# Experts' bias rows joined to the transposed input by DMA, and the stack copies moved from VectorE to ScalarE

**Profile.** One profiled execution on the slowest core, in us unless ns is written; L12 is line 12 of the kernel. 1 busy time (PEld: TensorE's weight loads), 2 busy tenths in 40 slices (PEclk: granted clock), 3 DMA queues, 4 the chain that ended last, 5 costly groups with the idle time before them and its releaser, 6 DMA issues.

```text
span 577.9 us, 19315 instructions
## 1 busy us (share of the span) xinstructions
PE 530.9 (92%) x5838; PEld 418.0 (72%) x5838; DVE 496.6 (86%) x2467; ACT 400.7 (69%) x814; POOL 289.5 (50%) x427
## 2 busy tenths in 40 slices
PE   5618999999999999999999999999999999999994
PEld 2605777778777777787878777787778777787773
DVE  5486999998898899898898889898898889898864
ACT  0236777677777777777778777777777787777761
POOL 2105454555555455555656455555656455555642
PEclk9967999999999999999999999999999999999999
DMA  3110222322112222221122222222122222221110
GB/s 97 44 36 12 45 49 56 57 47 57 33 40 45 54 54 54 45 54 42 36 48 46 54 54 54 45 54 45 36 46 46 54 54 54 45 54 39 31 34 19
DMA packets 88359, 27.12 MB, mean 47 GB/s; under 512 B 69495, under 2 KB 88333, under 8 KB 88334
## 3 DMA queue, kind: packets, MB, share of 16 engines
q1 hardware_dynamic: 88334, 26.81, 22.3%
HBM read 5.83 MB, written 4.19 MB: 17 GB/s over the span
## 4 chain that ended last, share of the span: by engine, by line
PE 51%; DVE 27%; issue 13%; DVEq 1%; POOL 1%; ACT 0%; POOLq 0%; ACTq 0%
PE ps_o L1319 13%; PE ps_z L1289 7%; DVE scrap L649 4%; PE ps_h L1212 4%; PE ps_s L1270 3%; PE ps_h L1213 3%; PE ps_h L1214 3%; PE ps_a L1248 3%; PE ps_o L1328 3%; DVE acc L768 2%; PE ps_h L1306 2%; DVE rope_qk L614 2%; PE ps_a L1256 2%; DVE acc L761 2%; PE ps_a L1249 2%
## 5 line engine op out<-in xcount | busy, mean ns | idle before, releaser
L1069 POOL TENSOR_SCALAR_AFFINE_SELECT probs<-probs 128x512 f32<-128x512 f32 x256 | 164.8, 649 | 159.4 <-ACT probs L983 156.6
L983 ACT ACTIVATE probs<-ps_s 128x768 f32<-128x768 f32 x256 | 193.5, 810 | 13.2 <-PE ps_s L1273 13.2
L1319 PE MATMUL ps_o<-w_sb,hid_t 128*128 128x128 f32 x1024 | 145.0, 285 | 0.0
L1319 PEld LDWEIGHTS ps_o<-w_sb,hid_t 128*128 128x128 f32 x1024 | 126.3, 191 | 18.0 <-issue 12.3
L990 ACT ACTIVATE hid_t<-ps_h 128x512 f32<-128x512 f32 x128 | 76.1, 595 | 58.5 <-PE ps_h L1306 55.1
L1289 PE MATMUL ps_z<-probs,vz 128*32 128x256 f32 (+1 forms) x2048 | 103.1, 330 | 0.1
L1289 PEld LDWEIGHTS ps_z<-probs,vz 128*32 128x32 f32 x2048 | 55.3, 109 | 42.3 <-POOL probs L1069 11.3
L1212 PE MATMUL ps_h<-xt_h,w_h 128*128 128x256 f32 x256 | 82.5, 322 | 0.1
L768 DVE SCALAR_TENSOR_TENSOR acc<-ps_o,scale_e,acc 128x128 f32<-128x128 f32 x192 | 58.1, 344 | 16.8 <-PE ps_o L1319 14.2
L1214 PE MATMUL ps_h<-xt_h,w_l 128*128 128x256 f32 x256 | 72.3, 283 | 0.0
L1213 PE MATMUL ps_h<-xt_l,w_h 128*128 128x256 f32 x256 | 71.8, 280 | 0.0
(11 more groups left out here) (169 smaller groups left out, 1070.0 us busy)
## 6 DMA issues: line engine op xcount, KB each, us to landing
x_in<-in_L_attn_x SPq DMA_DIRECT2D x32, 128.0 KB, 2.1
out<-y SPq DMA_DIRECT2D x32, 128.0 KB, 1.8
qk_t<-stack SPq DMA_TRANSPOSE x64, 3.2
w_raw<-in_L_ffn_w SPq DMA_DIRECT2D x1, 512.0 KB, 4.2
w_sb<-in_L_ffn_w SPq DMA_DIRECT2D x1, 512.0 KB, 3.8
b_raw<-in_L_ffn_ln_b SPq DMA_DIRECT2D x12, 1.0 KB
consts<-in_constants SPq DMA_DIRECT2D x1, 136.0 KB, 2.7
consts<-in_constants SPq DMA_DIRECT2D x1, 90.0 KB, 2.4
```

What stands on the lines that cost most here:

```text
L983: a.activation(probs[g % 2][:, heads, :], ps_s[:, heads, 0:3 * 128], ACT.Square, scale=1.0 / DH).then_inc(s_probs.sem, 1)
L1069: g_.affine_select(out=diagonal, in_=diagonal, compare_op=ALU.is_ge, fill=0.0, base=0, pattern=[[0, 2], [0, 2], [1, 128]], channel_multipl ...
L1319: last = t_.matmul(ps_o[:, t * D:(t + 1) * D], hid_t[e % 2][:, at:at + 128], w2_sb[:, e * CH + c, :], start=(c == 0), stop=(c == CH - 1))
```

**Old kernel.**

| what | value |
|---|---|
| time, median of 3 | 580.35 us (578.73 to 580.82) |
| profiled execution, its time and span | 579.63 us, 577.9 us |
| busy over the span: PE, DVE, ACT, POOL | 530.9, 496.6, 400.7, 289.5 us |
| busy from 60 to 300 us: PE, DVE, ACT, POOL | 232.06, 217.82, 178.24, 128.03 us of 240 |
| granted TensorE clock from 60 to 300 us | 1.00 |
| mean DMA share from 60 to 300 us | 0.23 |
| chain of waits by engine | PE 51%, DVE 27%, issue 13% |

**Reference program.**

```python
xn = layernorm(x)                                # x: 32 x 256 x 128
q, k, v = split16(xn @ Wq.T + bq), ...           # 16 heads of 8
q, k = rope(rmsnorm(q, norm_w)), rope(rmsnorm(k, norm_w))
pattern = square(q @ k.T / 8) * causal
attn = xn + (pattern @ v) @ Wo.T
g = softmax(layernorm(xn, rn_g, rn_b) @ router_w.T)
w, idx = top2(g);  w = w / (sum(w) + 1e-8)
hid = relu(layernorm(xn @ w1, ln_g, ln_b))       # 4 experts, 256 hidden
ffn = sum over the two chosen of w * (hid @ w2)
out = x + attn + layernorm(ffn, on_g, on_b)
```

**Patch.** The fourth matmul goes. DMA copies `xt_h` and `xt_l` four times over, one copy for each expert, into `xe_h` and `xe_l`, and two further transfers put the four deviations' high and low halves into the last row of each copy; `ln_b` is loaded into the last row of `w1_g`. ScalarE writes both high slots of the stacks in four activations and copies the low halves into their second slots. VectorE loses three kinds of copies (k, q, and a third set of deviations), and the steps of all engines are put in another order.

```diff
+            load(loaded_b, w1_g[D - 1:D].rearrange("p e h -> p (e h)"), ln_b.rearrange("e h -> (e h)").unsqueeze(0))
...
+            def copy_x(n, p):
+                sp.wait_ge(s_xt_h.sem, s_xt_h.at(n, 1))
...
+                copies = [128, EXPERTS, SEQ]
+                sp.dma_start(xe_h[p][:].bitcast(F32), xt_h[p][:].bitcast(F32).unsqueeze(1).to_broadcast(copies)).then_inc(x_copied[p].sem, 16)
+                sp.wait_ge(s_xt_l.sem, s_xt_l.at(n, 1))
+                sp.nop(nofuse=True)
+                sp.dma_start(xe_l[p][:].bitcast(F32), xt_l[p][:].bitcast(F32).unsqueeze(1).to_broadcast(copies)).then_inc(x_copied[p].sem, 16)
+
+            def place_std(j, p):
+                sp.wait_ge(x_copied[p].sem, x_copied[p].at(j - p, 32))
+                sp.nop(nofuse=True)
+                sp.wait_ge(s_std_t.sem, s_std_t.at(j, 1))
+                sp.nop(nofuse=True)
+                for k, xe in enumerate((xe_h, xe_l)):
+                    sp.dma_start(xe[p][D - 1:D, :, :].bitcast(F32),
+                                 std_t[p][k * EXPERTS:(k + 1) * EXPERTS, :].bitcast(F32)).then_inc(std_placed[p].sem, 16)
...
             def batch(j, p):
                 n, q = j + 1, 1 - p
+                if exists(j):
+                    place_std(j, p)
+                if exists(n):
+                    copy_x(n, q)
...
-            def stack_k(n):
...
-            def stack_q(n):
...
-                    v.tensor_copy(std_cols[:, :, 64:64 + EXPERTS], std_high).then_inc(s_std_cols.sem, 1)
...
-                a.activation(stack[:].rearrange("p t k h s d -> p (t k h) s d")[:, :, 0, :],
-                             rope_qk[:].rearrange("p (h d) -> p h d", d=DH), ACT.Copy).then_inc(s_high.sem, 1)
+                halves = rope_qk[:].rearrange("p (t k h d) -> p t k h d", t=NT, k=2, d=DH)
+                for k, slots in enumerate((slice(0, 4, 3), slice(0, 3, 2))):
+                    for t in range(NT):
+                        last = a.activation(stack[:, t, k, :, slots, :],
+                                            halves[:, t, k].unsqueeze(2).to_broadcast([128, HEADS, 2, DH]), ACT.Copy)
+                last.then_inc(s_high.sem, 1)
+
+            def copy_low(n):
+                act.wait_ge(s_low.sem, s_low.at(n, 1))
+                for k in range(2):
+                    last = a.activation(stack[:, :, k, :, 2 + k, :], stack[:, :, k, :, 1, :], ACT.Copy)
+                last.then_inc(s_stack.sem, 1)
...
             def hidden(j, p, e):
 
                 if e == 0:
-                    pe.wait_ge(s_std_t.sem, s_std_t.at(j, 1))
+                    pe.wait_ge(std_placed[p].sem, std_placed[p].at(j - p, 32))
...
-                    three_passes(dst, (w1_h[:, cols], w1_l[:, cols]), (xt_h[p][:], xt_l[p][:]), stop=False)
-                    last = t_.matmul(dst, b_rows[:, cols], std_t[p][:], start=False, stop=True)
+                    last = three_passes(dst, (w1_h[:, cols], w1_l[:, cols]), (xe_h[p][:, e, :], xe_l[p][:, e, :]))
...
                     weigh_values(j, p, 0)
+                    scores(j, p, 2)
                     hidden(j, p, 1)
-                    scores(j, p, 2)
+                    weigh_values(j, p, 1)
                     expert_out(j, p, 0)
+                    scores(j, p, 3)
+                    weigh_values(j, p, 2)
                     hidden(j, p, 2)
-                    weigh_values(j, p, 1)
-                    scores(j, p, 3)
                     expert_out(j, p, 1)
                     hidden(j, p, 3)
-                    weigh_values(j, p, 2)
                     weigh_values(j, p, 3)
```

More of the change, by code:

```diff
@@ L116, in build @@
         ones_row = sb("ones_row", [1, 128])
-        b_raw = sb("b_raw", [128, EXPERTS, HID])
         w2_sb = sb("w2_sb", [128, EXPERTS * CH, D])
@@ L136, in build @@
         gram_l = sb("gram_l", [128, EXPERTS * D], F32R)
-        b_rows = sb("b_rows", [128, EXPERTS * HID], F32R)
         cos_t = sb("cos_t", [128, NT, DH])
@@ L149, in build @@
         qk_t = [sb(f"qk_t{p}", [128, 2 * NG, SEQ], F16) for p in range(2)]
-        std_t = [sb(f"std_t{p}", [128, SEQ], F32R) for p in range(2)]
+        std_t = [sb(f"std_t{p}", [2 * EXPERTS, SEQ], F32R) for p in range(2)]
+        xe_h = [sb(f"xe_h{p}", [128, EXPERTS, SEQ], F32R) for p in range(2)]
+        xe_l = [sb(f"xe_l{p}", [128, EXPERTS, SEQ], F32R) for p in range(2)]
         rq_t = [sb(f"rq_t{p}", [128, SEQ]) for p in range(2)]
@@ L177, in build @@
         std = sb("std", [128, NV])
-        std_cols = sb("std_cols", [128, NT, 96])
+        std_cols = sb("std_cols", [128, NT, 2 * EXPERTS])
         lg2 = sb("lg2", [128, NT, EXPERTS])
@@ L216, in build @@
         loaded_ln = signal("loaded_ln", 16)
-        loaded_b = signal("loaded_b", 16 * 3 * EXPERTS)
+        loaded_b = signal("loaded_b", 16)
         loaded_out = signal("loaded_out", 16 * 2)
@@ L226, in build @@
         v_chain = signal("v_chain", 1)
-        b_zeroed = signal("b_zeroed", 1)
         vz_zeroed = signal("vz_zeroed", 1)
@@ L250, in build @@
         w1_done = signal("w1_done", 1)
-        b_high = signal("b_high", 1)
-        b_done = signal("b_done", 1)
         ident16_done = signal("ident16_done", 1)
@@ L276, in build @@
         s_low = signal("s_low", 1)
-        s_stack = signal("s_stack", 2)
+        s_stack = signal("s_stack", 1)
         stack_turned = [signal(f"stack_turned{p}", NT * 16 // 2) for p in range(2)]
@@ L286, in build @@
         s_std = signal("s_std", 1)
-        s_std_cols = signal("s_std_cols", 3)
+        s_std_cols = signal("s_std_cols", 2)
         s_std_ps = signal("s_std_ps", 1)
         s_std_t = signal("s_std_t", 2)
+        x_copied = [signal(f"x_copied{p}", 2 * 16 // 2) for p in range(2)]
+        std_placed = [signal(f"std_placed{p}", 2 * 16 // 2) for p in range(2)]
         s_lg = signal("s_lg", 4)
@@ L359, in _ @@
             load(x_loaded[1], x_in[1][:], x_v[:, NT:2 * NT, :])
[L360 to L364, removed]
+            sp.wait_ge(w1_scaled.sem, 1)
+            load(loaded_b, w1_g[D - 1:D].rearrange("p e h -> p (e h)"), ln_b.rearrange("e h -> (e h)").unsqueeze(0))
             sp.wait_ge(on_b_zeroed.sem, 1)
@@ L369, in _ @@
             load(loaded_out, on_g_all[:], on_g.partition_broadcast(128))
+            def copy_x(n, p):
+                sp.wait_ge(s_xt_h.sem, s_xt_h.at(n, 1))
+                sp.nop(nofuse=True)
+                if s_hid.due(n - 2, NG):
+                    sp.wait_ge(s_hid.sem, s_hid.at(n - 2, NG))
+                    sp.nop(nofuse=True)
[6 more added lines that the diff above has]
+                sp.wait_ge(x_copied[p].sem, x_copied[p].at(j - p, 32))
+                sp.nop(nofuse=True)
+                sp.wait_ge(s_std_t.sem, s_std_t.at(j, 1))
+                sp.nop(nofuse=True)
+                for k, xe in enumerate((xe_h, xe_l)):
+                    sp.dma_start(xe[p][D - 1:D, :, :].bitcast(F32),
+                                 std_t[p][k * EXPERTS:(k + 1) * EXPERTS, :].bitcast(F32)).then_inc(std_placed[p].sem, 16)
             def turn_stacks(n, p):
-                sp.wait_ge(s_stack.sem, s_stack.at(n, 2))
+                sp.wait_ge(s_stack.sem, s_stack.at(n, 1))
+                sp.nop(nofuse=True)
                 if s_scores.due(n - 2, NG):
                     sp.wait_ge(s_scores.sem, s_scores.at(n - 2, NG))
-                sp.nop(nofuse=True)
+                    sp.nop(nofuse=True)
                 for t in range(NT):
@@ L418, in setup_first @@
                     v.memset(var[p][:], 0.0).then_inc(v_chain.sem, 1)
-                    v.memset(std_t[p][:].bitcast(F32), 0.0).then_inc(v_chain.sem, 1)
                     v.memset(xt_h[p][:].bitcast(F32), 1.0).then_inc(v_chain.sem, 1)
@@ L422, in setup_first @@
                 v.memset(std_cols[:], 0.0).then_inc(v_chain.sem, 1)
-                link(v.memset(qk_s[:, 2:3], 1.0), 10)
+                link(v.memset(qk_s[:, 2:3], 1.0), 8)
                 v.nop(nofuse=True).then_inc(xt_set.sem, 1)
@@ L497, in setup_gram @@
                 dve.wait_ge(w1_centred.sem, 1)
-                v.tensor_tensor(w1_g[:].rearrange("p (b e) h -> p b (e h)", b=2),
-                                w1_c[:].rearrange("p (b e) h -> p b (e h)", b=2), ps_s[:, 2:4, :],
+                v.tensor_tensor(w1_g[0:D - 1].rearrange("p (b e) h -> p b (e h)", b=2),
+                                w1_c[0:D - 1].rearrange("p (b e) h -> p b (e h)", b=2), ps_s[0:D - 1, 2:4, :],
                                 ALU.mult).then_inc(w1_scaled.sem, 1)
@@ L514, in setup_last @@
                                 ALU.subtract).then_inc(w1_done.sem, 1)
[L515 to L518, removed]
                 dve.wait_ge(on_b_high.sem, 1)
@@ L542, in newton2 @@
                     dve.wait_ge(s_root2.sem, s_root2.at(m, k))
+                if k == 2 and exists(m - 2) and s_scale_e.due(m - 2, NT):
+                    dve.wait_ge(s_scale_e.sem, s_scale_e.at(m - 2, NT))
                 newton(k, s_root2, root2_in[:], root2_r[:], root2_a[:], root2_b[:], root2[:])
```

(102 more changed lines are left out.)

**Estimate beforehand.** The prediction took TensorE to set the loop's pace: 580 us, less 31 for the removed matmuls, plus 8 for ScalarE's delays and waits at the join, gave 557 us, range 545 to 577.

**Effect.** New time over old: 0.9733, so faster.

The changed kernel takes 564.1 us (median of 4 runs, 563.76 to 564.62) against 580.04 us in the same runs: a ratio of 0.9733, 95% interval 0.9714 to 0.9753, 15.9 us less. The profiled execution took 564.2 us with a span of 562.5 us.

The account below looks back on a forecast made before the run.

Parts of the forecast that it names:

- 31 us off TensorE: On TensorE, eight bias matmuls a batch, 256 in all, go: 0.12 us each in the chain, 31 us in the run.
- 8 us given back: Added to the time for ScalarE's delays and waits at the DMA join: 8 us.
- The premise that TensorE sets the pace: In the loop, TensorE's matmuls are busy 232 of 240 us and its chain covers about two thirds of a batch.
- Taking 0.7 us of copies a batch from VectorE: VectorE loses 0.7 us of stack copies a batch, 23 us in all, which keeps it from becoming the limit.
- ScalarE gains 38 to 58 us and is no limit: ScalarE's activations and copies add 1.2 to 1.8 us a batch on 401 busy: near 80% of the span, no limit.
- The DMA join fits in 4 us of slack: Between the std row's being ready and the batch's first expert matmul, 4 us suffice for two small transfers.
- The way to the other side: Std rows queue behind a 512 KB copy, 1.5 us late each batch: 48 us cost, near 597 us; slower had chance 0.16.

**Why the prediction was right in its number and wrong in its reasons.**

The prediction was 557 us in a range of 545 to 577, made of 31 us off TensorE and 8 us given back; the kernel took 564.1, 15.9 us less than before. The main cause of that outcome: the loop's pace passed from TensorE to a chain that runs mainly through VectorE and is stretched by waits behind GpSimd's reads of SBUF, so that in the new order of steps the removed matmuls gave 5.4 us, behind 10.6 from the moved copies. With the GpSimd masks (the causal masks, which read the scores in SBUF) replaced by writes of about the same length, the changed kernel took 541.6 us; so 22.5 us of what the change opened is held back by this one thing. That the number fell into the range was partly luck: most of the gain came from a step that the sum put at nothing.

- *The removed matmuls take 31 us off the end.* This is the step that failed. With a fourth matmul of the same shape put back into the changed kernel, it took 569.5 us: they are worth 5.4 us. TensorE's own saving was sized about rightly (541.6 with write-only masks against 569.5, both with TensorE as the limit, is 27.9 us), but it is not what the kernel ended on. The premise that TensorE sets the pace was not quite true before the change: with the fourth matmul and TensorE in charge a batch takes 16.09 us, and the kernel before took 16.23 and, in its first 200 us, 16.6 or more. The page before had the sign of it: VectorE already held 27% of the chain, and the distance to it was not worked out.
- *Taking 0.7 us of copies a batch from VectorE only keeps it from becoming the limit.* It was worth more than that. With the copies back on VectorE the changed kernel took 589.3 us, 25 us more; with the fourth matmul in both, 580.1 against 569.5, 10.6 us. Without this move, removing the matmuls in the new order made the kernel slower, 589.3 us against 580.1.
- *The new order of the steps* was not priced. By itself it is worth nothing: with the copies and the fourth matmul back, and the join's transfers running, the new order took 580.1 us, the time before. But the move of the copies pays only in it: in the old order, the move alone took 589.3 us against 582.1, and the trace points to the reason: four activations of 1.33 us together stand between the rope and the low half, where VectorE waited 12.2 us in the run. So the 16 us belong to order, move and join together, about 11 to the move inside the new order and 5 to the matmuls; no part does it alone. The join in the old order was not tried.
- *ScalarE gains 38 to 58 us and is no limit.* Right that it is no limit, and the size came out just under: 36.8 us more busy, 78% of the span. Giving the time back to VectorE made the kernel slower, and with write-only masks the kernel reached 541.6 us with ScalarE as busy as in the changed one, 437.5 us.
- *The DMA join fits in 4 us of slack.* Right: 4.1 us lie between the deviations' being ready and their first use, and no wait of TensorE for the join's transfers shows. The way to the other side, a late join that ends near 597 us, did not happen.
- *8 us are given back.* A place-holder for waits, too small and for the wrong engine: 564.1 us is 15 us above 580 - 31, and 22.5 above the run with write-only masks; the loss lies in VectorE's waits and not in ScalarE or the join.

That VectorE waits for GpSimd is shown by three things: an operation on two elements takes 563 ns on average beside masks that read SBUF and 153 beside memsets that only write; formed from one SBUF input it also takes 153 ns, and the wait passes to the next operation with two inputs (176 to 494 ns); and the whole run follows, by 22.5 and by 4.3 us. The Trainium skill says so on the page "SBUF — State Buffer", in "Who interferes with whom": a VectorE instruction with two SBUF inputs contends with a GpSimd instruction that reads SBUF, and not with one that only writes it. The trace agrees, 563 against 153 ns.

Left open: why exactly the fourth matmul makes the kernel faster by 9 us when the copies are on VectorE. Without it, TensorE waits 40.0 us in all for VectorE to take up the experts' output, behind operations that meet a mask; with it, these waits are gone and the masks meet other operations. No run isolates it.

**What to carry to other kernels.**

Before pricing work taken off the limiting engine, price the next chain: here 31 us off TensorE ended at a VectorE chain 0.13 us a batch behind it. Compare each small VectorE operation's mean with its shortest; where an operation on a few elements takes half a microsecond, look at what GpSimd reads at that time, and move it, give it one SBUF input, or let GpSimd read at another time; the wait can pass to the next operation, so that here 13 us off one operation gave 4.3 us. Moving work to a freer engine can lose where its consumer stands right behind it; move the consumer back as well.

**What was not expected of the hardware.**

- The wait behind GpSimd is not a slowdown by some per cent: two elements took 154 ns alone and up to 592 ns beside a mask.
- `xn`, an operation with one tensor input from SBUF, is stretched as well, 595 ns on average against 333 at the least (503 in the kernel before), and stayed at 529 beside memsets that only write. The same page and section of the Trainium skill says that `tensor_scalar` can, under conditions, enter a mode that uses both ports, and that VectorE in such a mode contends with GpSimd; the 529 ns beside memsets agree, and no run shows which mode `xn` ran in.
- Activations of 256 elements show 404 ns each, but four in a row take 1.33 us from first start to last end, 0.33 each; one of 512 took 0.62.
- Copying 1 MB a batch within SBUF raised the mean DMA share from 0.23 to 0.44 between 60 and 300 us, and the 128 KB loads of the input landed in 2.2 us instead of 2.1, the transposes in 3.2 as before.
